# Second attention with row scores five heads ahead, and the end of the first attention with f16 bias products and a third-order root step

### What does this kernel compute?

```python
# first attention, behind both branches: tokens of 16 channels
att = jnp.concatenate([x1, x2], axis=-1) @ proj_w + proj_b
mu = att.mean(-1, keepdims=True)
var = ((att - mu) ** 2).mean(-1, keepdims=True)
normed = (att - mu) * lax.rsqrt(var + EPS) * ln_w + ln_b
tok = tok + normed
...
# second attention: S = 512 rows here, D = 256, 16 heads of hd = 16
scores = jnp.einsum('bhqd,bhkd->bhqk', q, k) / norm
causal = jnp.tril(jnp.ones((S, S), dtype=bool))[None, None]
scores = jnp.where(causal, scores, mask_value)
attn = jax.nn.softmax(scores, axis=-1)
out = jnp.einsum('bhqk,bhkd->bhqd', attn, v)
...
x = x + attn_a(_layernorm(x))
x = x + ffn(_layernorm(x))
x = x + attn_b(_layernorm(x))
x = x + ffn(_layernorm(x))
```

### Which lines change?

In `attention_b` the row scores go from four to five heads ahead of the column scores, and head 4's use the ring of banks like the first four. The order of TensorE's work at the start is another: row scores of heads 4, 5 and 6 stand before the column scores of head 2, those of 7 and 8 before the first values, and the runs of `keep_clock` are placed otherwise. ScalarE writes the high part of the values before it splits the next pair of maxima, and splits a pair ahead of the exponentials instead of between them. The outputs are collected by six, six and four heads in three banks of their own instead of by four in two banks that are used twice, so `rows_out` of the first two groups stands behind all maxima.

In the end of the first attention the bias is written by f16 products of a matrix with two rows of ones and the bias's high and low f16 parts, four products of 512 columns, as many as before; the copies of the second branch's turned result are shared between ScalarE and VectorE; the inverse root takes one Newton-like step with other constants and one third-order step in the place of three Newton steps; and in stage 3 three quarters of the products are halved by VectorE before TensorE sums them, where two were.

```diff
--- before.py
+++ after.py
@@ -41,9 +41,10 @@
 NH, HD = 16, 16
 HG = P // HD
 OW = 2 * HD + 1
-CHUNK = 4
+CHUNK = 6
 PR = 3
 EPS = 1e-5
+ROOT_BITS, ROOT_LINE, ROOT_CUBE, ROOT_LAST = 0x5F202000, 1.6808161, 0.70257502, 0.375
 NEG = -1e30
...
@@ -151,7 +152,8 @@
         conv = sb("conv", [P, 2, 3, HCH])
         proj = sb("proj", [CH, CH])
         bdp_w = sb("bdp_w", [P, WIN, CH])
-        pb_wide = sb("pb_wide", [P, ROWS])
+        bias_parts = sb("bias_parts", [P, 2, CH], f16)
+        two_rows = sb("two_rows", [P, P], f16)
         conv_bias = sb("conv_bias", [CH, 1])
         conv_bias_wide = sb("conv_bias_wide", [CH, P])
         a_row = sb("a_row", [P, 3, CH])
...
@@ -407,7 +408,7 @@
         WB_AT, WB_PIECES = NCH - 6, 5
-        HALVED = {0: (0, 1, 2, 3), 3: (2, 3)}
+        HALVED = {0: (0, 1, 2, 3), 3: (1, 2, 3)}
         def halved_by(stage, n):
@@ -444,6 +445,14 @@
                     b = by_token(br, 0)[:, g].unsqueeze(2).broadcast_to([P, WIN, WIN, HCH])
                 nc.vector.tensor_tensor(prod[br][:, :, g].rearrange("p a (b c) -> p a b c", b=WIN), a, b, ALU.mult
                                         ).then_inc(s["a_product"], 1)
+
+        def second_half(t, f, m):
+
+            return t[BLK:].rearrange("p f (i a r) -> p f a i r", a=WIN, r=4)[:, f, 4 * m:4 * m + 4]
+
+        def second_turned(f, m):
+
+            return bank(6 + m)[BLK:].rearrange("p (a f i r) -> p f a i r", f=2, i=16, r=4)[:, f]
         def add_attention(dve, n):
@@ -515,7 +524,11 @@
                     nc.gpsimd.memset(half_neg[:], -0.5).then_inc(s["constants_set"], 1)
                     nc.gpsimd.memset(zeros[:], 0.0).then_inc(s["constants_set"], 1)
                     nc.gpsimd.memset(ones[:], 1.0).then_inc(s["constants_set"], 1)
-                    pool.wait_ge(s["constants_set"], 3)
+                    nc.gpsimd.memset(two_rows[:], 0.0).then_inc(s["constants_set"], 1)
+                    pool.wait_ge(s["constants_set"], 4)
+                    for n in (0, GRP):
+                        nc.gpsimd.memset(two_rows[n:n + 1], 1.0).then_inc(s["constants_set"], 1)
+                    pool.wait_ge(s["constants_set"], 6)
                     for n in range(2):
                         pool.wait_ge(s["a_var_ready"], n + 1)
@@ -577,6 +590,9 @@
                     act.wait_ge(s["a_branch_t_ready"], 1)
                     nc.scalar.copy(brt[0:BLK].rearrange("p a b -> p (a b)"), bank(4, 2)[0:BLK]
                                    ).then_inc(s["a_branch_t_out"], 1)
+                    act.wait_ge(s["a_branch_t_ready"], 2)
+                    for f in range(HALVES):
+                        nc.scalar.copy(second_half(brt, f, 1), second_turned(f, 1)).then_inc(s["a_second_t_out"], 1)
                     weight_hi(act, 0)
                     for m in range(2):
...
@@ -692,14 +708,13 @@
                                                start=True, stop=True)
                     ins.then_inc(s["a_branch_t_ready"], 1)
-                    pe.wait_ge(s["pb_wide_ready"], 1)
-                    for m in range(2):
-                        nc.tensor.matmul(bank(2 + m), ident, pb_wide[:], start=True, stop=False,
-                                         skip_group_check=True)
-                    for m in range(2):
-                        nc.tensor.matmul(bank(m), ident, pb_wide_w, start=True, stop=False, skip_group_check=True)
+                    pe.wait_ge(s["a_bias_ready"], 2)
+                    for m in range(4):
+                        nc.tensor.matmul(bank(m).rearrange("p (t c) -> p t c", c=CH), two_rows[:],
+                                         bias_parts[:, 1 - m // 2].unsqueeze(1).broadcast_to([P, ROWS // CH, CH]),
+                                         start=True, stop=False, skip_group_check=True)
                     pe.wait_ge(s["a_branch_t_out"], 1)
-                    pe.wait_ge(s["a_second_t_out"], 1)
+                    pe.wait_ge(s["a_second_t_out"], 2 * HALVES)
                     for first, weights, ready in ((2, bdp, "a_proj_ready"), (0, bdp_w, "a_weighted_ready")):
                         for j in range(RT):
                             for h in range(HALVES):
@@ -779,10 +794,10 @@
                             link(nc.vector.tensor_tensor(rows, rows, mean.unsqueeze(2).broadcast_to([n, w, CH]), ALU.add))
                         link(nc.vector.tensor_tensor(pb_w[:], pb_, lw, ALU.mult))
                         nc.vector.tensor_tensor(bdp_w[:], bdp[:], lw.unsqueeze(1).broadcast_to([P, WIN, CH]), ALU.mult)
-                        for wide_, row in ((pb_wide[:], pb_), (pb_wide_w, pb_w[:])):
-                            ins = nc.vector.tensor_copy(wide_.rearrange("p (t c) -> p t c", c=CH),
-                                                        row.unsqueeze(1).broadcast_to([P, ROWS // CH, CH]))
-                        ins.then_inc(s["pb_wide_ready"], 1)
+                        for n, row in enumerate((pb_, pb_w[:])):
+                            link(nc.vector.tensor_copy(bias_parts[:, n], row))
+                            nc.vector.tensor_tensor(bias_parts[GRP:GRP + 1, n], row[GRP:GRP + 1], bias_parts[GRP:GRP + 1, n],
+                                                    ALU.subtract).then_inc(s["a_bias_ready"], 1)
                     def scale_powers():
@@ -851,12 +866,8 @@
                     dve.wait_ge(s["a_branch_t_ready"], 2)
-                    o = brt[BLK:].rearrange("p f (i a r) -> p f a i r", a=WIN, r=4)
-                    for m in range(2):
-                        for f in range(HALVES):
-                            ins = nc.vector.tensor_copy(o[:, f, 4 * m:4 * m + 4], bank(6 + m)[BLK:].rearrange(
-                                "p (a f i r) -> p f a i r", f=2, i=16, r=4)[:, f])
-                    ins.then_inc(s["a_second_t_out"], 1)
+                    for f in range(HALVES):
+                        nc.vector.tensor_copy(second_half(brt, f, 0), second_turned(f, 0)).then_inc(s["a_second_t_out"], 1)
                     decode_values(dve, 0)
                     decode_codes(dve, link, 1)
@@ -867,19 +878,23 @@
                     dve.wait_ge(s["a_att_var"], 2)
                     link(nc.vector.tensor_scalar(v16[:], v16[:], 1.0 / CH, EPS, ALU.mult, ALU.add))
-                    link(nc.vector.tensor_scalar(r16[:].bitcast(i32), v16[:].bitcast(i32), -0.5, float(0x5F3759DF),
+                    link(nc.vector.tensor_scalar(r16[:].bitcast(i32), v16[:].bitcast(i32), -0.5, float(ROOT_BITS),
                                                  ALU.mult, ALU.add))
-                    for _ in range(3):
-                        link(nc.vector.scalar_tensor_tensor(t16[:], r16[:], -0.5, r16[:], ALU.mult, ALU.mult))
-                        link(nc.vector.tensor_tensor(t16[:], t16[:], v16[:], ALU.mult))
-                        link(nc.vector.scalar_tensor_tensor(r16[:], t16[:], 1.5, r16[:], ALU.add, ALU.mult))
+                    link(nc.vector.scalar_tensor_tensor(t16[:], r16[:], -ROOT_CUBE, r16[:], ALU.mult, ALU.mult))
+                    link(nc.vector.tensor_tensor(t16[:], t16[:], v16[:], ALU.mult))
+                    link(nc.vector.scalar_tensor_tensor(r16[:], t16[:], ROOT_LINE, r16[:], ALU.add, ALU.mult))
+                    link(nc.vector.tensor_tensor(t16[:], r16[:], r16[:], ALU.mult))
+                    link(nc.vector.tensor_tensor(t16[:], t16[:], v16[:], ALU.mult))
+                    link(nc.vector.scalar_tensor_tensor(t16[:], t16[:], -10.0 / 3.0, t16[:], ALU.add, ALU.mult))
+                    link(nc.vector.scalar_tensor_tensor(r16[:], t16[:], 5.0, r16[:], ALU.add, ALU.mult))
                     dve.wait_ge(s["a_xn_biased"], 1)
                     for m in range(2):
                         h = slice(m * TH, (m + 1) * TH)
                         dve.wait_ge(s["a_weighted_ready"], m + 1)
-                        link(nc.vector.tensor_tensor(half_of(att, m), bank(m).rearrange("p (t c) -> p t c", c=CH),
-                                                     r16[:, h].unsqueeze(2).broadcast_to(full), ALU.mult))
+                        link(nc.vector.scalar_tensor_tensor(
+                            half_of(att, m), bank(m).rearrange("p (t c) -> p t c", c=CH), ROOT_LAST,
+                            r16[:, h].unsqueeze(2).broadcast_to(full), ALU.mult, ALU.mult))
                         for j in range(m * RT // 2, (m + 1) * RT // 2):
                             nc.vector.tensor_tensor(
                                 tok.rearrange("p (j c w) -> p j w c", j=RT, c=CH)[:, j],
@@ -1161,8 +1176,8 @@
         ring = 2
         steps = NH + 2
-        FILLED = {2: 4, 4: 2}
-        LEAD = 4
+        AHEAD = 5
+        PAIRED = 4
         SHARED = 3
@@ -1179,11 +1194,11 @@
         def score_base(n):
-            return ring * (n % 2) if n < LEAD else 0
+            return ring * (n % 2) if n < PAIRED else 0
         def out_bank(c):
-            return bank(6 + c % 2)[:, 0:QT * CHUNK * OW].rearrange("p (j n c) -> p j n c", j=QT, c=OW)
```

(117 more changed lines are left out.)

### Where does the old version spend its time?

One profiled execution on the slowest core, in us unless ns is written; L12 is line 12 of the kernel. 1 busy time (PEld: TensorE's weight loads), 2 busy tenths in 40 slices (PEclk: granted clock), 3 DMA queues, 4 the chain that ended last, 5 costly groups with the idle time before them and its releaser, 6 DMA issues. The chain is left out here.

```text
span 256.4 us, 4228 instructions; the slowest of 8 cores (250.0 to 256.4 us)
## 1 busy us (share of the span) xinstructions
PE 212.7 (83%) x1613; PEld 150.1 (59%) x1613; DVE 181.3 (71%) x383; ACT 95.0 (37%) x152; POOL 35.9 (14%) x37
## 2 busy tenths in 40 slices
PE   8489999994007999999899977998969566999993
PEld 2279999964003656556465633565646342788882
DVE  3569999997787999999996566776674654243342
ACT  2326000131113553535565312345756562233230
POOL 2310000000002000000000002324854561000000
PEclk9979999999556999999999999999985957799999
DMA  6655941000635000000000000045000000000001
GB/s 133 199 135 177 223 135 56 0 3 0 71 89 205 4 3 1 0 3 0 0 1 3 0 5 4 20 116 143 5 3 0 6 1 0 3 0 3 0 3 41
DMA packets 17291, 11.49 MB, mean 45 GB/s; under 512 B 9571, under 2 KB 14835, under 8 KB 17267
## 3 DMA queue, kind: packets, MB, share of 16 engines
q1 hardware_dynamic: 12566, 10.63, 15.3%
q10 hardware_dynamic: 4704, 0.58, 1.4%
HBM read 9.81 MB, written 1.38 MB: 44 GB/s over the span
## 5 line engine op out<-in xcount | busy, mean ns | idle before, releaser
L993 PE MATMUL banks<-row_memory,w_hi 128*128 128x256 f16 (+1 forms) x264 | 56.7, 325 | 0.0
L259 PE MATMUL banks<-w_hi 128*128 128x512 f16 x75 | 25.3, 475 | 22.1 <-PEq L896 17.9
L1019 PE MATMUL banks<-w_hi,arena 128*128 128x256 f16 x192 | 35.1, 273 | 1.4 <-DVE arena L1070 1.3
L993 PEld LDWEIGHTS banks<-row_memory,w_hi 128*128 128x128 f16 x264 | 26.3, 100 | 14.1 <-ACT row_memory L946 0.9
L993 PE MATMUL banks<-row_memory,w_lo 128*128 128x256 f16 (+1 forms) x132 | 32.1, 325 | 0.0
L1070 DVE TENSOR_TENSOR arena<-arena 128x512 f16<-128x512 f32 x24 | 16.5, 688 | 22.0 <-ACT arena L960 22.0
L259 PEld LDWEIGHTS banks<-w_hi 128*128 128x128 f16 x75 | 8.1, 115 | 33.1 <-issue 29.0
L953 ACT ACTIVATE arena<-banks,c_ge 128x512 f32<-128x512 f32 x24 | 16.3, 681 | 28.4 <-PE banks L993 28.4
L396 ACT ACTIVATE w_hi<-wf 128x1024 f16<-128x1024 f32 x12 | 12.7, 1057 | 34.1 <-DVE wf L377 24.4
L654 PE MATMUL banks<-arena,con 128*128 128x128 f32 x208 | 25.0, 275 | 0.0
L654 PEld LDWEIGHTS banks<-arena,con 128*128 128x128 f32 x208 | 24.0, 192 | 0.0
(11 more groups left out here) (169 smaller groups left out, 336.6 us busy)
## 6 DMA issues: line engine op xcount, KB each, us to landing
arena<-in_b_qkv_t SPq DMA_DIRECT2D x1, 1280.0 KB, 6.0
arena<-in_gate_scale_t SPq DMA_DIRECT2D x4, 256.0 KB
arena<-in_up_scale_t SPq DMA_DIRECT2D x4, 256.0 KB
arena<-in_down_scale_t SPq DMA_DIRECT2D x4, 256.0 KB
row_memory<-in_x SPq DMA_DIRECT2D x4, 128.0 KB, 3.4
con<-in_consts SPq DMA_DIRECT2D x1, 512.0 KB, 16.4
row_memory<-in_x_rows SPq DMA_DIRECT2D x1, 512.0 KB, 15.7
xna<-scratch SPq DMA_DIRECT2D x4, 128.0 KB
```

The source lines that it names most:

```text
L259: nc.tensor.matmul(o, w_hi[0][:, F - P:F], w_hi[0][:, F - ROWS:F], start=True, stop=True)
L993: ins = nc.tensor.matmul(o[:, g * rows:(g + 1) * rows][:, cols], w[:, c:c + P], xx[:, kt, cols], start=n == 0, stop=n == 3 * KT - 1)
L1019: ins = nc.tensor.matmul(down_tile(j), v[i % R][:, g * rows + j * P:g * rows + (j + 1) * P], w[:, c:c + D], start=False, stop=end and v is ...
```

### What were the times without the change?

| | |
|---|---|
| median of 3 runs | 258.93 us (258.0 to 286.19) |
| the profiled execution's own time | 258.35 us |
| its span on the slowest core (core 1) | 256.4 us |
| spans of the eight cores | 250.0 to 256.4 us |
| granted TensorE clock, mean of a core | 0.905 to 0.928 |
| PE (TensorE products) busy | 212.7 us, 83% |
| DVE (VectorE) busy | 181.3 us, 71% |
| ACT (ScalarE) busy | 95.0 us, 37% |
| POOL (GpSimd) busy | 35.9 us, 14% |
| first instruction of `feed_forward(False)` | 78.4 us |
| first products of `attention_b` | about 157.9 us |
| restart of the rows' root behind `attention_b` | 215.1 us |

### What was predicted before the run?

Exponentials were to set the second attention's pace while maxima are ready. Its 4.5 us (5.8 less 1 and 0.3) plus the first attention's 1.2 gave 5.7 us; with a little off for other cores, 253.2 us, range 250.3 to 257.0.

### What happened to the run time?

New time over old: 0.9688, so faster.

The kernel after takes 251.22 us (median of 5 runs, 249.59 to 251.75) where the kernel before took 259.41 us beside it. The ratio of the times is 0.9688, with a 95% interval of 0.9638 to 0.9738: 8.1 us less. One of the five executions of the kernel before was in the slower state (286.19 us) and does not count in the ratio. The profiled execution took 249.59 us, with a span of 247.8 us on its slowest core.

A forecast was written before the change was run, and what follows sets the result against it.

The forecast's parts named there:

- The main cause: Second attention, heads 4 to 12: VectorE stops in the first two output groups, leaving the next pair's maxima untaken; 5.8 us less.
- The wait that was none: Second attention, first two output groups: VectorE waits 3.7 us for values, then works on them, while maxima are not taken.
- Eight heads at 1.77 us: Second attention, heads 4 to 12: the pace from head 4 to 6 holds throughout, 14.2 us instead of 20.0.
- One microsecond lost at the new start: Second attention, ahead of head 4: values' high part, two value products and row scores stand first, costing 1 us.
- longer groups: End of the second attention: the longer output groups cost 0.3 us.
- The first attention, 1.2 us: End of the first attention: variance 0.3 to 0.8 us earlier and root's steps 0.5 us less, together 1.2 us, reaching the barrier.
- The bias products: End of the first attention: f32 products hold TensorE about 3.5 us; in f16 they should take about a quarter.
- the conversion of the first weights: End of the first attention: squares wait behind ScalarE's 1.06 us for these, so only 0.3 to 0.8 us reach the variance.
- The additional halving: End of the first attention: it costs VectorE about as much as the shared copies save.
- The way to a slower kernel: Second attention: TensorE falls to the lower clock early, heads stay at 2.50 us, start 2 us later; near 260 us.

### Why was the prediction right, and where its terms were off?

The prediction was 253.2 us, with a range of 250.3 to 257.0, and a gain that comes nearly all from the second attention. Measured were 251.2 us, 8.1 us below the kernel before instead of 5.7. The direction and the place were right, and the cause that carried most of the sum, output groups between the maxima, was the main one. How it works was told partly wrong, and the single terms were off in both directions, so that part of the closeness of the sum is luck.

**The main cause.** VectorE worked on an output group between the row maxima of two heads, twice in the second attention. Each group held it for 1.8 to 2.3 us, 1.1 to 1.6 of them in two small operations that read two SBUF operands each, and meanwhile no maxima were taken, no pair of maxima could be turned, and the column scores and exponentials of the next heads waited. With only the groups moved behind all maxima the kernel took 254.23 instead of 259.14 us, and from the exponential of head 4 to that of head 12 it was 14.45 instead of 20.0 us. With only those two operations of each group moved, it was 14.66 us. The loss of 5.55 us has two parts. With more filler products in the wait, which held TensorE's granted clock at 1.00, the eight heads took 18.2 us (and the kernel 257.11 us beside 258.64), so 1.8 us came from the lower clock (0.50, which is 1.2 GHz) after TensorE's wait. The other 3.75 us are the stop: with the clock held, a pair of heads with a group in it takes 5.61 us, where it takes 3.63 without, and the pair behind the first group gets 0.2 back.

**The wait that was none.** The prediction said that VectorE stops in the first two groups because it waits there 3.7 us for values, and then works on them. It did not wait there. Both waits of that row (2.39 and 1.26 us) stand in front of the third and the fourth group, behind all maxima, where no head's maxima are left to be held up. What held the loop was VectorE's own work in the group, 1.27 us of it in a multiplication that takes 0.29 us in the last group. The prediction also had no term for the clock behind the wait. Neither changed its sum, because that was taken from the pace of the heads and not from the wait.

**Eight heads at 1.77 us.** The prediction took the pace between heads 4 and 6 for the pace that an undisturbed loop would keep, 14.2 us for eight heads. The groups alone do give 14.45 us. The whole change gives 12.2 us (median of the cores), 1.53 us a head. This is the term that was sized too small, by 2 us, because 1.77 us was itself a wait: TensorE came to each turn of the maxima before VectorE had taken them. With the lead put back from five heads to four in the kernel after, the kernel took 252.71 us and that stretch 14.03 instead of 12.2 us, so the fifth head is worth 1.8 us of it. The floor could have been read: ScalarE's exponential (0.70 us), conversion (0.72 us) and half a split (0.13 us) make 1.55 us a head, a little more than was measured, because one instruction starts up to 0.1 us before the end of the last. After the change ScalarE is busy for 12.17 of 13 us.

**One microsecond lost at the new start.** It was a gain. From the exponential of head 0 to that of head 4 the kernel after takes 8.6 us where before took 9.8. This belongs to the new order at the start: it is 8.5 and 8.3 us too with the groups put back and with the lead of four, and 9.8 us in every kernel with the old order. What part of the order does it was not isolated. At the end, 0.3 us were put down for longer groups. The stretch behind the last exponential is 7.0 us in both kernels (7.4 with the groups alone moved), and the three heads ahead of it took 0.5 us less.

**The first attention, 1.2 us.** Alone it gave nothing: 259.41 us beside 259.14, ratio 1.0024 (0.9997 to 1.0051). The step's inside was about right. The bias products fell from 3.5 to 1.04 us, and the conversion of the first weights on ScalarE still stood in front of the squares; it starts at 56.92 us where it was 56.57 before, on cores whose stages stand 0.3 us apart, so at the same place. From the second branch's transposes to the scaling by the root it is 10.2 instead of 11.6 us. The additional halving costs 0.3 to 0.5 us rather than nothing: TensorE now waits for it, as the timeline of the kernel after shows.

```profile
47.61 1.16 PE L670 MATMUL banks<-arena,con 128*128 128x128 f32 x8 [0.96 <-DVE arena L423]
```

So 0.9 us reach the barrier, and two later stretches whose code is unchanged take it back. The first part of the feed-forward layer is up to 0.8 us longer on some cores (a kernel with the old first attention showed that too), and the start of the second attention is 1.1 us longer in the median, behind one DMA issue that takes 1.0 to 1.65 us instead of 0.35. That issue took over 1.0 us on 22 of the 32 profiled cores of the four kernels with the changed first attention, and on none of the 32 cores of the four kernels without (four of those 32 had a start 1.5 us longer all the same, so there is another reason, which was not read). Why code that is not changed issues more slowly is open; no run tells it.

**The sum.** In medians of the cores the second attention fell by 8.4 us: 7.8 between heads 4 and 12, 1.2 before, 0.5 behind, less 1.1 for the slower start. Of the 7.8 us, 5.55 are the groups moved alone in the old order; what is left, 2.25 us, is the fifth head of lead for the most part (1.8 us measured from the other side). The parts overlap: with the groups put back between the maxima in the kernel after, it took 255.07 us, and the eight heads 16.1 instead of 12.2 us. So in the new order the groups cost 3.9 us, less than 5.55; that the longer lead hides the rest was not shown apart from the rest of the order.

**The way to a slower kernel** was that TensorE falls to the lower clock early in the stage. It didn't: from 14 us ahead of the first exponential to that of head 12 the granted clock is 1.00 on all eight cores. In the kernel before it was 1.00 up to head 6, and from 183 to 196 us 0.81 on the slowest core. Before, the lower clock came behind the waits; with the waits gone TensorE had 214 products in 13 us to do.

### What carries over to other kernels?

Where one engine feeds a loop through a small result (here row maxima), anything else that this engine does between two such results is paid for by the whole loop as soon as it is longer than the engine's slack: 0.6 us was nearly free here and 2.3 us, twice, cost 5.55 us of 20, 1.8 of them through the lower clock behind the waits. The repair that worked here is another place for it, and room (here a third bank) to leave the result lying; with reciprocal and reduction left in their places and only the other two operations moved, two banks were enough. A faster operation at the old place was not tried. To size such a change, don't take the best pair of steps seen before as the floor; add up one step's busy time on each engine, since the best pair may itself hold a wait. And a change far ahead of the stage of interest should be timed alone, even when its own lines in the trace have become shorter.

### What did the runs show of the hardware?

A VectorE multiplication of 128x128 f32 with both operands in SBUF takes 0.27 to 0.29 us while GpSimd is idle, and 0.84 to 1.37 us while GpSimd subtracts 128x640 tiles (1.4 us each); an addition of the same size took 0.29 and 1.38 us. In the first two groups of the kernel before, on all eight cores, the multiplication ended 0.14 or 0.15 us behind GpSimd's subtraction, wherever in the subtraction it had begun. Maxima, which read one operand in PSUM, keep their 1.02 us a pair beside the same subtractions. The Trainium skill, page "SBUF — State Buffer", section "Who interferes with whom", states that a VectorE instruction with two SBUF inputs contends with a GpSimd instruction that reads SBUF, and one with at most one SBUF input does not. By that rule the multiplication stands until the subtraction has ended; the trace agrees, with 1.27 us where 0.29 are its own.

On seven of eight cores a TensorE wait of 1.93 us in an otherwise busy stretch was followed by a granted clock of 0.50, on the slowest core for all of the 4.36 us from 192.00 us on. On the eighth the same wait (1.94 us) left it at 1.00. So such a wait can cost the clock and need not; what decides it was not found. What it cost is the same by two ways: 20.0 us for the eight heads against 18.18 on that core, and against 18.2 with filler products. With filler products in its place and a wait of 0.21 us left, the clock stayed at 1.00:

```profile
192.12 2.10 PE L259 MATMUL banks<-w_hi 128*128 128x512 f16 x9
194.44 0.27 PE L1409 MATMUL banks<-con,nmax 128*4 128x128 f32 x1 [0.21 <-DVE nmax L1536]
```
